# A decoder layer on one core: Toeplitz scratch written in eight parts, convolution pairs made three groups ahead

**Trace summary.** How to read it: one execution, slowest core, us unless ns; L and a number is a source line. 1 busy time by engine, 2 the same in 40 slices (tenths; PEclk the granted TensorE clock), 3 DMA queues, 4 the chain that set the end, 5 groups by cost and what they waited for, 6 DMA issues and landing times.

```text
span 1738.4 us, 22782 instructions
## 1 busy us (share of the span) xinstructions
PE 1508.1 (87%) x8624; PEld 747.6 (43%) x8624; DVE 1255.2 (72%) x1785; ACT 577.5 (33%) x896; POOL 329.6 (19%) x209
## 2 busy tenths in 40 slices
PE   3237888867888876788999999999999999999998
PEld 2225666543333334343444444444444444444443
DVE  4338999857999999866758568478477487586544
ACT  2336777742222221333223223232233233232221
POOL 2225666654544541000000000000000000000000
PEclk9768999997999997899999999999999999999999
DMA  6773443304111110201101002002011011000001
GB/s 226 175 179 111 120 141 104 105 22 109 32 35 31 31 31 1 73 0 37 37 1 48 26 1 71 4 11 62 0 35 39 2 37 37 1 1 1 25 25 49
DMA packets 59976, 90.16 MB, mean 52 GB/s; under 512 B 4660, under 2 KB 37940, under 8 KB 59352
## 3 DMA queue, kind: packets, MB, share of 16 engines
q1 hardware_dynamic: 56816, 80.25, 16.3%
q10 hardware_dynamic: 3048, 8.41, 1.5%
HBM read 61.31 MB, written 27.26 MB: 51 GB/s over the span
## 4 chain that ended last, share of the span: by engine, by line
PE 53%; DVE 5%; ACT 1%; issue 0%; DVEq 0%; ACTq 0%
PE ff_p_gate L1267 18%; PE ff_p_down L1283 17%; PE ff_p_up L1267 17%; DVE ff_w_lo L1166 1%; DVE ff_hidden L1394 0%; DVE ff_gated L1391 0%; DVE weights L854 0%; DVE ctx_transposed L1370 0%; DVE ff_tanh_arg L1386 0%; DVE ff_hidden_lo L1399 0%; ACT ff_hidden_hi L1340 0%; ACT ff_tanh L1337 0%; DVE sign_bits L843 0%; DVE ff_stats L882 0%; DVE ff_cubic L1385 0%
## 5 line engine op out<-in xcount | busy, mean ns | idle before, releaser
L1267 PE MATMUL ff_p_gate<-ctx_transposed,norm_t 128*128 128x512 f16 x1024 | 308.8, 383 | 9.0 <-DVE ff_w_lo L1166 5.4
L1267 PE MATMUL ff_p_up<-ctx_transposed,norm_t 128*128 128x512 f16 x1024 | 305.1, 380 | 0.2 <-DVE ff_hidden L1394 0.2
L979 PE MATMUL p_conv<-pairs_hi,toeplitz_halves 128*128 128x512 f16 x640 | 197.0, 382 | 54.3 <-issue 42.0
L1283 PE MATMUL ff_p_down<-norm_t,ff_hidden_hi 128*128 128x512 f16 x512 | 194.7, 380 | 3.2 <-DVE residual L1364 3.0
L1267 PE MATMUL ff_p_gate<-ctx_transposed,ff_w_lo 128*128 128x512 f16 x512 | 196.4, 384 | 0.0
L1283 PE MATMUL ff_p_down<-ff_w_lo,ff_hidden_hi 128*128 128x512 f16 x512 | 194.8, 380 | 0.0
L1283 PE MATMUL ff_p_down<-norm_t,ff_hidden_lo 128*128 128x512 f16 x512 | 194.7, 380 | 0.0
L1267 PE MATMUL ff_p_up<-ctx_transposed,ff_w_lo 128*128 128x512 f16 x512 | 194.0, 379 | 0.0
L1332 ACT ACTIVATE ff_cubic<-ff_p_gate 128x512 f32<-128x512 f32 x128 | 76.3, 596 | 349.0 <-PE ff_p_gate L1267 349.0
L1385 DVE TENSOR_SCALAR ff_cubic<-ff_cubic 128x512 f32<-128x512 f32 x128 | 54.5, 426 | 184.8 <-ACT ff_cubic L1332 184.3
L343 POOL TENSOR_TENSOR p_lo<-p,p_hi 128x512 f16<-128x512 f32 x128 | 152.9, 1199 | 164.2 <-ACT p_hi L572 163.8
(11 more groups left out here) (145 smaller groups left out, 2480.7 us busy)
## 6 DMA issues: line engine op xcount, KB each, us to landing
qk_rows<-qk SPq DMA_DIRECT2D x96, 128.0 KB, 2.0
qk_stacked<-qk_rows SPq DMA_DIRECT2D x64, 192.0 KB, 2.7
codes<-packed SPq DMA_DIRECT2D x16, 768.0 KB
code_scales<-scales SPq DMA_DIRECT2D x16, 768.0 KB
toeplitz_rows<-norm_t SPq DMA_DIRECT2D x1, 10240.0 KB, 54.2
toeplitz_halves<-toeplitz_rows SPq DMA_DIRECT2D x32, 256.0 KB, 3.1
ctx_natural<-ctx_natural_in ACTq DMA_DIRECT2D x8, 512.0 KB, 3.7
ctx_transposed<-ctx_t ACTq DMA_DIRECT2D x4, 1024.0 KB, 6.4
```

Source lines behind the costliest of these rows:

```text
L979: last = nc.tensor.matmul(pY[r][:, c * PAIRS:(c + 1) * PAIRS], toe[:, g % TR, half, cols], v_[:, g % KR, pairs_of], start=(n == 0), stop=( ...
L1267: last = nc.tensor.matmul(bank[:], w[:, r, hc // 2, third, e, cols], x_[:, q, e, tokens], start=(m == 0), stop=(m == 11))
L1283: last = nc.tensor.matmul(pD[t][:], h_[:, k % 2, tile], w[:, r, hc // 2, 2, hc % 2, :], start=(hc == 0 and m == 0), stop=(hc == HC - 1 and ...
```

**Starting point.**

| what | value |
|---|---|
| median of 3 runs | 1742.17 us (1740.71 to 1742.28) |
| the profiled execution's own time | 1740.31 us |
| its span | 1738.4 us |
| TensorE busy | 1508.1 us (87%) |
| VectorE busy | 1255.2 us (72%) |
| ScalarE busy | 577.5 us (33%) |
| GpSimd busy | 329.6 us (19%) |
| mean granted TensorE clock | 0.957 |

**Reference program.**

```python
def _L0_xattn_ref(v, k, bias, x1, x2, num_heads):      # B=8, D=256 positions, L=512, num_heads=8
    H = D // num_heads                                 # 32 groups of 8 positions
    kv = vr[:, :, :, None, :] * x2r[:, :, None, :, :]  # pairs: 8 x 8 products in a group, per batch
    k_f = rfft(k, n=2 * L)
    y = irfft(rfft(kv, n=2 * L) * k_f[None, :, None, None, :], n=2 * L)[..., :L]   # causal convolution
    y = y + kv * skip
    out = einsum('bhijl,bhil->bhjl', y, x1r)           # weigh and sum
    return out.reshape(B, D, L)

x = x + _L0_attn_ref(_layernorm(x), ...)               # 8 batches x 16 heads, 256 x 256 scores
x = x + _L0_xattn_ref(_layernorm(x), k, fside, ctx, ctx, 8)
x = x + _L0_ffn_ref(_layernorm(x), ...)                # 512 -> 4096 -> 512, gate and up
```

**Change tried.** The one write of the scratch on SyncE's queue becomes eight writes of four groups each, issued from ScalarE's queue at steps 12, 20, ..., 68 of attention; whoever needs the scratch waits for all eight. In mixing, VectorE makes the products three groups ahead of the group that it weighs instead of two, with the same two buffers, and GpSimd's rest of group g also waits until the products of group g + 1 are made.

```diff
+ROW_PARTS = 8
...
             def _(sp):
...
-                    if m == 3:
-                        sp.wait_ge(s_klo, 1)
-                        sp.dma_start(t_rows[:, :, 0:2 * T_PAD],
-                                     k_halves.rearrange("g h w -> g (h w)").unsqueeze(1).to_broadcast([XG, P, 2 * T_PAD])
-                                     ).then_inc(s_rows, 16)
...
             def _(act):
...
+                def write_rows(n):
+                    if n == 0:
+                        act.wait_ge(s_klo, 1)
+                    of = slice(n * XG // ROW_PARTS, (n + 1) * XG // ROW_PARTS)
+                    act.dma_start(t_rows[of, :, 0:2 * T_PAD],
+                                  k_halves[of].rearrange("g h w -> g (h w)").unsqueeze(1).to_broadcast(
+                                      [XG // ROW_PARTS, P, 2 * T_PAD])).then_inc(s_rows, 16)
...
                     if b == B // 2 and t == 0:
-                        act.wait_ge(s_rows, 16)
+                        act.wait_ge(s_rows, 16 * ROW_PARTS)
...
                         if b + 2 < B:
                             load_ctx(b + 2)
+                    if m % 8 == 4 and 0 <= m // 8 - 1 < ROW_PARTS:
+                        write_rows(m // 8 - 1)
...
                 def _(sp):
-                    sp.wait_ge(s_rows, 16)
+                    sp.wait_ge(s_rows, 16 * ROW_PARTS)
...
                 def _(pool):
                     for g in range(XG):
                         pool.wait_ge(s_kvhi, g + 1)
+                        pool.wait_ge(s_kv, min(g + 2, XG))
                         nc.gpsimd.tensor_tensor(kv_lo[:, g % KR], kv32[:, g % 2], kv_hi[:, g % KR],
                                                 ALU.subtract).then_inc(s_kvlo, 1)
...
                     pairs(0)
                     pairs(1)
+                    pairs(2)
                     for g in range(XG - 1):
-                        if g + 2 < XG:
-                            pairs(g + 2)
+                        if g + 3 < XG:
+                            pairs(g + 3)
                         if g:
                             sums(g - 1)
                         weigh(g)
```

**Effect.** Change in run time: +13.7%.

| what | before | after |
|---|---|---|
| median | 1741.82 us | 1980.95 us (1976.92 to 1982.49, 4 runs) |
| ratio to before | | 1.137, 95% interval 1.1351 to 1.139 |
| the profiled execution's own time | 1740.31 us | 1982.49 us |
| its span | 1738.4 us | 1980.7 us |
| mean granted TensorE clock | 0.957 | 0.887 |

What follows compares the result with a forecast made beforehand. Attention was held by the row-maxima wait behind SyncE's scratch write, mixing by VectorE. 1742 - 48 (attention) - 40 (mixing) = 1654 us; predicted 1653 us, range 1641 to 1672 us.

Steps and rivals of the forecast that it cites:

- The mixing stage: Mixing: VectorE bounds the 8.24 us group and products wait for GpSimd's pass; near 6.75 us after, 40 us saved net.
- The rival: Mixing: sums stand still during GpSimd's pass, cycle near 10.9 us, time about 1774 us; chance of any slowdown over 0.2%: 0.04.
- The wait of 50 us in attention: Attention: TensorE's 50.4 us wait for row maxima queued behind SyncE's scratch write goes; 48 us taken back.
- An eighth of the write: Attention: each of eight parts is about 6.8 us of transfer, much like the 1,024 KB context loads at 6.4 us.
- From ScalarE's queue nothing urgent stands behind a part: Attention: parts on ScalarE's queue delay nothing urgent; 2 us left for eight issues and shared transfer engines.

**Why the prediction was wrong.**

The main cause of the slowdown is that each of the eight writes, called a part here, reads from four neighbouring SBUF partitions. Such a write ran on about four of sixteen transfer engines (busy share 0.24) at 28 GB/s, with 0.373 us for each 2560-byte packet, while the single write before had sixteen engines, 0.190 us and 211 GB/s. A part is 128 packets on each of its four engines, so 128 x 0.373 = 48 us; with the small packets that passed between them its packets ran over 51.6 to 53.9 us, about the 54.2 us of the whole write of before, and there are eight. Drawing each part from all 32 partitions, with nothing else changed, brought the kernel from 1980.95 to 1675.08 us. The forecast of 1653 us had attention 48 us shorter and mixing 40 us shorter; attention became 287.5 us longer and mixing 48 us shorter.

- *The mixing stage: VectorE bound, products held up by GpSimd's pass, 40 us to win.* Right, and slightly too small. With the mixing part alone the kernel gained 46.5 us; the products fell from 3.86 to 2.28 us and a group from 8.24 to 6.66 us (6.75 predicted). The rival, that the sums would stand still for the pass as the products did, did not happen: they took 2.28 us beside it. The Trainium skill, "SBUF — State Buffer", section "Who interferes with whom", says that a VectorE instruction with two SBUF inputs contends with a GpSimd instruction that reads SBUF, and one with at most one SBUF input, outside its 2-port modes, does not; these traces agree on both, 3.86 us for the products beside the pass against 2.28 away from it, and 2.28 for the sums beside the pass against 2.27 before.

- *The wait of 50 us in attention lies in the order of SyncE's queue and goes with it.* Right as to what there was to win, but only in part as to the cause. With the eight issues kept and their bytes cut to 10 KB each, attention ended at 352.2 us instead of 399.2, 47 us earlier, where 48 had been put down, and the kernel took 1649.06 us. With the whole write moved to ScalarE's queue in one piece, so that only the order of the queue was gone, attention ended at 383.8 us, 15 of those 47 us earlier: the larger share of the wait came with the bytes on the shared transfer engines.

- *An eighth of the write is an eighth of its 54.2 us, about 6.8 us, like a context load of similar size.* This is the step that failed. It scaled a transfer by its bytes and left its shape aside: the context load fills 128 partitions, the part reads four neighbours. Three ways to draw the same 1280 KB tell what the shape does. From 32 partitions a packet took 0.186 us, a part landed in 8.4 us and the kernel took 1675.08 us. From four partitions eight apart, again on some four engines, a packet took 0.104 us and the kernel 1696.32 us. From four neighbours a packet took 0.373 us and the kernel 1980.95 us. So the engines are few because the slices have only four groups, and slow because four engines draw on one set of four neighbours, which gave about 27 GB/s to four engines as to two. Spreading the partitions also spreads the places in memory written to; that these are not the limit is argued, not shown (a store of 1024 KB to one stretch of memory landed in 4.3 us).

  The Trainium skill has both halves. "DMA: Bandwidth & Descriptors", section "Why a DMA increments its semaphore by 16 and not by 1", says that such a transfer runs on the largest number of engines, up to 16, that divides the size of the slowest dimension on both sides: four here, sixteen for 32 groups, and the busy shares of 0.24 and of 97.5% agree. "SBUF — State Buffer", section "Door 1: The DMA port swizzle", says that four neighbouring partitions, from a multiple of four on, share a port and that a port gives 27.2 GB/s; the 27.5 GB/s measured on one set of four agree.

- *From ScalarE's queue nothing urgent stands behind a part; 2 us for shared transfer engines.* The second miss, and the reason why a slow part is not merely slow. The other queue has the same transfer engines behind it. While the first part ran, in 7 us without any computing, its queue moved 64 packets and SyncE's queue 65, and together they took 23.3% of the engines' time, less than four of sixteen: SyncE's small packets, most of them 0.027 us long, waited in turn behind packets of 0.373 us. The query and key rows of one quad of heads, issued from 84.38 us on, were in place only at 124.80, 40.4 us later; for the next quad, which met the part's end, it was 3.8 us (128.69 to 132.45). The row maxima stand behind these rows on SyncE's queue, and this is how each slow part stopped the whole pipeline; the 18 waits for them sum to 325.3 us. Even with each part drawn from 32 partitions the kernel took 26 us more than with writes of 10 KB, not 2. With that, the predicted 1653 us would have missed by 22 us for the best form of the same idea.

TensorE was also granted a lower clock while it mostly stood idle, 0.55 to 0.59 in the stretches between 80 and 125 us, near the lower of its two levels (1.2 and 2.4 GHz), and still 0.57 from 125 to 140 us, when matmuls ran again. It is a small part of the loss: TensorE's busy time grew by 27 us in all (1508.1 to 1535.0), against 287 us in attention.

**What to carry to other kernels.**

Before a transfer is cut into parts, ask which partitions and how many engines each part has: cut it along a dimension that leaves the partition dimension whole, since here eight parts of four neighbouring partitions took 1980.95 us and eight parts of all 32 took 1675.08. Moving a transfer to another queue takes away the order of the queue, not the sharing of the transfer engines: moved in one piece, the write still left the kernel at 1681.15 us, against 1649.06 with its bytes taken out, and a run of the second kind gives the price. Where two engines hold each other up, as the products and GpSimd's pass did, putting one behind the other can be worth more than overlap: a group fell from 8.24 to 6.66 us.

**What the runs showed of the hardware that was not expected.**

- Four neighbouring SBUF partitions gave about 27 GB/s to two or four transfer engines alike, 26.9 and 27.5 GB/s with packets of 0.190 and 0.373 us, and 24.6 GB/s to a single engine, with packets of 0.104 us. The count of engines on each four is worked out from the busy shares and an even spread.
- A transfer engine share of 0.24 over a stretch can be a full bottleneck: beside a transfer on some four engines, the wide transfers of another queue passed one packet at a time on those engines, and rows that were in place after 3.8 us otherwise took 40.4 us.
